# U rows interleaved hi and lo, the first two groups run block by block, the repeating product as one rounded matmul

## The diff under test

The first two groups (chunk 0 against the blocks 4 and 5, as each chunk of the first stage now begins at block 4) load, round and split their stationary tables in halves, and run together, all three passes of both for one block before the next block. `tu2`, `tu3`, the stacks and `repeat` have the order (rank, hi and lo) where they had (hi and lo, rank). The coupling is split into a rounded part and a rest in the 128 rows of `vparts`, and `ps_rep` is one matmul of rounded operands. In a tile, ScalarE rounds `h2T` before the mixing matrix, and both engines split the late rows (`ud_hi`, `ud_lo`) after it; the mixing matrix's transfers are issued ahead of `load_md`; the product with `udb` stands behind the two other products of `h2T`; the last output store is in three parts; the warm-up has 14 matmuls for 17. The diff, cut to its core (renamed views and semaphore counts left out):

```diff
-    GROUPS = [(c, s) for c in D_CHUNKS for s in M0_BLOCKS + [B0_BLOCK]]
+
+    TOGETHER, HALF_KB = 2, KB // 2
+    M0_FIRST = M0_BLOCKS[HALF_KB:] + M0_BLOCKS[:HALF_KB]
+    GROUPS = [(c, s) for c in D_CHUNKS for s in M0_FIRST + [B0_BLOCK]]
...
+    def stats(g):
+
+        return g - TOGETHER + 1
+
+    def slot_loads(g):
+
+        return g // RING + (1 if g % RING >= TOGETHER else 0)
+
+    def halves(g, h):
+
+        return h * TOGETHER + g + 1
...
-    tu2 = nc.dram_tensor("tu2", (NE2, 2, RANK, D), F32R, kind="Internal").ap()
-    tu3 = nc.dram_tensor("tu3", (NE3, 2, RANK, D), F32R, kind="Internal").ap()
+    tu2 = nc.dram_tensor("tu2", (NE2, RANK, 2, D), F32R, kind="Internal").ap()
+    tu3 = nc.dram_tensor("tu3", (NE3, RANK, 2, D), F32R, kind="Internal").ap()
...
-        repeat = sb("repeat", [2 * BR, BT, 2, RANK, 2])
+        repeat = sb("repeat", [4 * BR, BT, RANK, 2, 2], F32R)
+        vsum = sb("vsum", [2 * BR, BR])
+        vparts = sb("vparts", [4 * BR, BR], F32R)
-        h2stack = sb("h2stack", [P, BT, 2, RANK, 2], F32R)
-        h3stack = sb("h3stack", [P, BT, 2, RANK, 2], F32R)
+        h2stack = sb("h2stack", [P, BT, RANK, 2, 2], F32R)
+        h3stack = sb("h3stack", [P, BT, RANK, 2, 2], F32R)
...
-                    sp.dma_start(table[e * n:(e + 1) * n, part, :, h * HALF:(h + 1) * HALF].bitcast(F32),
-                                 rst[q % 2][part][:, :].bitcast(F32)).then_inc(st_rows[q % 2], 16)
+                    rows = table[e * n:(e + 1) * n, :, part, h * HALF:(h + 1) * HALF].rearrange("a r c -> (a r) c")
+                    sp.dma_start(rows.bitcast(F32), rst[q % 2][part][:, :].bitcast(F32)).then_inc(st_rows[q % 2], 16)
...
-            load_stat(0)
-            for k in range(KB):
+            def load_half(g, h):
+                own = slice(h * HALF_KB, (h + 1) * HALF_KB)
+                sp.dma_start(sraw[g][:, own, :], stat[GROUPS[g][1]][:, own, :]).then_inc(ld_half[g][h], 16)
+
+            load_half(0, 0)
+            load_piece(0, 0)
+            load_half(1, 0)
+            for k in range(1, HALF_KB):
                 load_piece(0, k)
-            for g in range(1, RING - 1):
+            load_half(0, 1)
+            load_half(1, 1)
+            for k in range(HALF_KB, KB):
+                load_piece(0, k)
+            for g in range(TOGETHER, RING - 1):
                 load_stat(g)
             sp.dma_start(lang_sb[:, :], lang_ids[None, :].to_broadcast([P, TILES * BT])).then_inc(ld_lang, 16)
...
-                    twice = table[chosen[b]].rearrange("h r c -> (h r) c")[:, None, :].to_broadcast([2 * RANK, 2, D])
+                    twice = table[chosen[b]].rearrange("r h c -> (r h) c")[:, None, :].to_broadcast([2 * RANK, 2, D])
...
                     load_up(b, chosen2.pop(b), tu2, up2, pe_up2, ld_up2)
                     load_up(b, chosen3.pop(b), tu3, up3, pe_out[2], ld_up3)
+                if front and not at(i, 0):
+                    load_mix(f)
                 if front and not at(i, TILES - 1):
                     load_md(f + 1)
                 if back and not at(b, 0):
                     store_out(b - 1)
-                if front and not at(i, 0):
-                    load_mix(f)
-            store_out(TILES - 1)
-            sp.wait_ge(st_out, 16 * TILES)
+            for n in range(3):
+                sp.wait_ge(dve_out[n], TILES)
+                sp.dma_start(out[TILES - 1][:, OX[n]], outb[:, OX[n]]).then_inc(st_out, 16)
...
-            stat_hi(0)
-            for k in range(KB):
+            def half_hi(g, h):
+                own = slice(h * HALF_KB, (h + 1) * HALF_KB)
+                if h == GROUPS[g][1] // HALF_KB:
+                    act.wait_ge(pool_stat, stat_adds(g))
+                else:
+                    act.wait_ge(ld_half[g][h], 16)
+                round_to(st[g][hi][:, own, :], sraw[g][:, own, :]).then_inc(act_half, 1)
+
+            half_hi(0, 0)
+            piece_hi(0, 0)
+            half_hi(1, 0)
+            for k in range(1, HALF_KB):
                 piece_hi(0, k)
-            stat_hi(1)
+            half_hi(0, 1)
+            half_hi(1, 1)
+            for k in range(HALF_KB, KB):
+                piece_hi(0, k)
...
                 if front:
-                    if not at(i, TILES - 1):
-                        ud_hi(f + 1)
                     act.wait_ge(dve_diff, f + 1)
                     nc.scalar.activation(gexp[:, :], gdiff[:, :], ACT.Exp).then_inc(act_exp, 1)
                     if not at(i, TILES - 1):
                         x_hi(f + 1, 1 - par)
+                if back:
+                    act.wait_ge(pe_h2T, b + 1)
+                    round_to(h2T[:, :], ps_h2T).then_inc(act_h2T, 1)
+                if front:
                     act.wait_ge(pool_mix, f + 1)
                     if not at(i, 0):
                         act.wait_ge(pe_mix, f)
                     round_to(mix[hi][:, :], mixid[:, :]).then_inc(act_mix, 1)
-                if back:
-                    act.wait_ge(pe_h2T, b + 1)
-                    round_to(h2T[:, :], ps_h2T).then_inc(act_h2T, 1)
-                if front:
+                    if not at(i, TILES - 1):
+                        ud_hi(f + 1)
...
-            stat_lo(0)
-            for k in range(KB):
+            def half_lo(g, h):
+                own = slice(h * HALF_KB, (h + 1) * HALF_KB)
+                dve.wait_ge(act_half, halves(g, h))
+                rest(st[g][lo][:, own, :], sraw[g][:, own, :], st[g][hi][:, own, :]).then_inc(dve_half, 1)
+
+            half_lo(0, 0)
+            piece_lo(0, 0)
+            half_lo(1, 0)
+            for k in range(1, HALF_KB):
                 piece_lo(0, k)
-            stat_lo(1)
+            half_lo(0, 1)
+            half_lo(1, 1)
+            for k in range(HALF_KB, KB):
+                piece_lo(0, k)
...
-            pick = [ident[0:2 * BR, part * BR:(part + 1) * BR].rearrange("p (b r) -> p b r", b=BT)[:, :, None, :]
-                    .to_broadcast([2 * BR, BT, 2, RANK]) for part in (hi, lo)]
-            for twin in range(2):
-                nc.vector.tensor_tensor(out=repeat[:, :, :, :, twin], in0=pick[0], in1=pick[1], op=ALU.add).then_inc(dve_set, 1)
-            bands = ident[:, :].rearrange("p (b h x) -> p b h x", b=BT, h=2)
+            for first in (0, 2 * BR):
+                rows = slice(first, first + 2 * BR)
+                pick = [ident[rows, first + part * BR:first + (part + 1) * BR].rearrange("p (b r) -> p b r", b=BT)[:, :, :, None]
+                        .to_broadcast([2 * BR, BT, RANK, 2]) for part in (hi, lo)]
+                for twin in range(2):
+                    nc.vector.tensor_tensor(out=repeat[rows, :, :, :, twin], in0=pick[0], in1=pick[1], op=ALU.add).then_inc(dve_set, 1)
+            bands = ident[:, :].rearrange("p (x h e) -> p x h e", h=2, e=2)
...
-                src = ps_o[0][rows, cols][:, None, :].to_broadcast([TB, 2, RANK])
+                src = ps_o[0][rows, cols][:, :, None].to_broadcast([TB, RANK, 2])
...
                     nc.vector.tensor_copy(va[:, :], ps_ud[:, 0:BR]).then_inc(dve_va, 1)
-                    dve.wait_ge(dve_va, 2 * f + 1)
-                    nc.vector.tensor_tensor(out=va[:, :], in0=ps_ud[:, BR:2 * BR], in1=va[:, :], op=ALU.add).then_inc(dve_va, 1)
+                    dve.wait_ge(dve_va, f + 1)
+                    nc.vector.tensor_tensor(out=vparts[0:2 * BR, :], in0=ps_ud[:, BR:2 * BR], in1=va[:, :], op=ALU.add).then_inc(dve_vsum, 1)
+                    nc.vector.tensor_tensor(out=vsum[:, :], in0=ps_ud[:, BR:2 * BR], in1=va[:, :], op=ALU.add).then_inc(dve_vsum, 1)
+                    dve.wait_ge(dve_vsum, 2 * f + 2)
+                    nc.vector.tensor_tensor(out=vparts[2 * BR:4 * BR, :], in0=vsum[:, :], in1=vparts[0:2 * BR, :].bitcast(F32),
+                                            op=ALU.subtract).then_inc(dve_vparts, 1)
...
                 if front:
                     gate(f)
                     if not at(i, TILES - 1):
-                        ud_lo(f + 1)
                         x_lo(f + 1, 1 - par)
                     dve.wait_ge(act_mix, f + 1)
                     rest(mix[lo][:, :], mixid[:, :], mix[hi][:, :]).then_inc(dve_mix, 1)
+                    if not at(i, TILES - 1):
+                        ud_lo(f + 1)
                 if back:
                     dve.wait_ge(pe_h3, b + 1)
                     for own in range(BT):
...
-            WARM_UP = 17
+            WARM_UP = 14
             pe.wait_ge(pool_const, 2)
             for _ in range(WARM_UP):
                 nc.tensor.matmul(ps_t[:, 0:P], ident[:, :], ident[:, :], start=True, stop=True)
 
-            for g in range(G):
-                c, s = GROUPS[g]
-                pe.wait_ge(dve_stat, g + 1)
+            def product(g, k):
+                c = GROUPS[g][0]
+                for m, (a, v) in enumerate(PASSES):
+                    last = nc.tensor.matmul(ps_g[g % BANKS][:, :], st[g % RING][a][:, k, :], mchunk[c % 2][v][:, k, :],
```

(77 more changed lines are left out.)

## The computation

```python
x = x + L0(x, itok_B_0_7)      # x W^T + 2 * top-2 gated LoRA over 8 experts, rank 16
x = x + L1(x, itok_B_0_15)     # a 64x64 mixing matrix per batch row, along the 64 tokens
x = x + L2(x, itok_B_4_50)     # (x B_req) A_req^T, rank 16, 64 adapters
x = x + L3(x, itok_B_0_23)     # x W^T + b + 2 * (x A) B, rank 16, 32 adapters
```

## Baseline

| | before |
|---|---|
| time, median of 3 runs | 966.25 us (961.8 to 968.56) |
| profiled execution: its own time, its span | 966.68 us, 964.9 us |
| PE busy | 945.7 us (98%) |
| PEld busy | 866.1 us (90%) |
| DVE busy | 486.7 us (50%) |
| ACT busy | 255.7 us (27%) |
| POOL busy | 98.3 us (10%) |
| granted TensorE clock, mean | 0.998 |
| DMA | 175.08 MB, mean 181 GB/s |

### Profiler output for the unedited kernel

How to read it: one execution, slowest core, us unless ns; L and a number is a source line. 1 busy time by engine, 2 the same in 40 slices (tenths; PEclk the granted TensorE clock), 3 DMA queues, 4 the chain that set the end, 5 groups by cost and what they waited for, 6 DMA issues and landing times.

```text
span 964.9 us, 14561 instructions
## 1 busy us (share of the span) xinstructions
PE 945.7 (98%) x5018; PEld 866.1 (90%) x5018; DVE 486.7 (50%) x1363; ACT 255.7 (27%) x524; POOL 98.3 (10%) x218
## 2 busy tenths in 40 slices
PE   8998999999999999999999999999999999999997
PEld 7876888887888889999999999999999999999996
DVE  6436444434423335556555555655565555556554
ACT  6325343333323222122212212221222122212211
POOL 1000010001001010011001001110011111001000
PEclk9999999999999999999999999999999999999999
DMA  7769676889675414654565465456545644664552
GB/s 260 228 184 323 226 253 216 277 280 289 209 234 190 154 66 130 180 166 124 170 177 151 134 182 181 126 157 169 172 125 173 181 144 125 186 180 131 157 158 88
DMA packets 92826, 175.08 MB, mean 181 GB/s; under 512 B 14161, under 2 KB 56146, under 8 KB 92754
## 3 DMA queue, kind: packets, MB, share of 16 engines
q1 hardware_dynamic: 92754, 174.17, 59.3%
HBM read 130.61 MB, written 49.81 MB: 187 GB/s over the span
## 4 chain that ended last, share of the span: by engine, by line
issue 42%; PE 35%; DMA 8%; POOL 6%; SPq 5%; DVE 2%; ACT 1%; POOLq 0%; DVEq 0%; ACTq 0%
PE ps_o L805 19%; PE ps_y L812 7%; PE ps_v L805 6%; DMA tu<-rows_lo 5%; DMA stat_raw<-stat 2%; POOL w_lo L470 2%; POOL w_hi L470 2%; PE ps_y L818 1%; POOL mixid L486 1%; SPq L302 1%; DMA mdraw<-t 1%; PE ps_o L824 1%; SPq L291 1%; POOL b_hi L479 1%; SPq L358 1%
## 5 line engine op out<-in xcount | busy, mean ns | idle before, releaser
L812 PE MATMUL ps_y<-w_hi,x_hi 128*128 128x408 f32 x768 | 272.9, 355 | 0.0
L812 PE MATMUL ps_y<-w_hi,x_lo 128*128 128x408 f32 x768 | 267.5, 348 | 0.0
L812 PE MATMUL ps_y<-w_lo,x_hi 128*128 128x408 f32 x768 | 266.8, 347 | 0.0
L812 PEld LDWEIGHTS ps_y<-w_hi,x_hi 128*128 128x128 f32 x768 | 146.3, 191 | 2.0 <-issue 0.3
L812 PEld LDWEIGHTS ps_y<-w_hi,x_lo 128*128 128x128 f32 x768 | 144.5, 188 | 0.1
L812 PEld LDWEIGHTS ps_y<-w_lo,x_hi 128*128 128x128 f32 x768 | 144.2, 188 | 0.2
L611 DVE TENSOR_TENSOR stat_lo<-stat_raw,stat_hi 128x1024 fp32r<-128x1024 f32 x61 | 74.8, 1226 | 42.9 <-ACT stat_hi L503 41.9
L503 ACT ACTIVATE u2s<-mdraw 128x256 fp32r<-128x256 f32 x32 | 13.4, 418 | 295.5 <-DMA mdraw<-t 295.5
L805 PE MATMUL ps_o<-chunk_a_hi,stat_hi 128*128 128x512 f32 x216 | 84.3, 390 | 1.9 <-DVE stat_lo L611 1.7
L805 PE MATMUL ps_o<-chunk_a_lo,stat_hi 128*128 128x512 f32 x216 | 84.1, 389 | 0.0
L805 PE MATMUL ps_o<-chunk_a_hi,stat_lo 128*128 128x512 f32 x216 | 84.1, 389 | 0.0
(11 more groups left out here) (132 smaller groups left out, 1467.3 us busy)
## 6 DMA issues: line engine op xcount, KB each, us to landing
up<-tu SPq DMA_DIRECT2D x128, 256.0 KB, 4.9
stat_raw<-stat SPq DMA_DIRECT2D x61, 512.0 KB, 5.4
mdraw<-t SPq DMA_DIRECT2D x128, 208.0 KB, 3.1
x_raw<-x SPq DMA_DIRECT2D x32, 512.0 KB, 3.8
out<-outb SPq DMA_DIRECT2D x32, 512.0 KB, 5.0
t<-md_a SPq DMA_DIRECT2D x16, 576.0 KB, 8.1
chunk_a_raw<-mov SPq DMA_DIRECT2D x24, 256.0 KB, 6.5
tu<-rows_hi SPq DMA_DIRECT2D x24, 256.0 KB
```

The lines of the kernel that those rows point to most:

```text
L812: last = nc.tensor.matmul(ps_y[n][:, 0:YB], xT[par][a][:, k, :], w[c][:, k, Y[n]], start=k == 0 and m == 0, stop=k == KB - 1 and m == len( ...
```

## Measured

The kernel now needs 2.8% less time.

| | before | after |
|---|---|---|
| time, median of 6 runs each | 966.5 us (961.8 to 968.56) | 938.5 us (938.02 to 939.2) |
| ratio, 95% interval | | 0.972 (0.9694 to 0.9746) |
| profiled execution: its own time, its span | 966.68 us, 964.9 us | 938.59 us, 936.8 us |
| PE busy | 945.7 us | 926.4 us (99%) |
| DVE, ACT, POOL busy | 486.7, 255.7, 98.3 us | 494.9, 258.7, 97.0 us |

A forecast was written before the change was run, and what follows sets the result against it. The prediction took TensorE, busy 98% of the span at full clock, as the bound. It summed savings of 2.7 + 6.4 + 2.5 + 0.4 = 12 us to 954.3 us and predicted 954.5 us, range 949 to 961.

The forecast's parts named there:

- the repeating product: In each of 32 tiles, the slot of about 0.45 us shrinks by 0.2 us once rounded in one pass, 6.4 us in all.
- the start: First two groups' 48 products, run together block by block, begin near 7.4 us and end by 18.6, about 2.7 us less.
- the wait for h2T: TensorE's five waits in the tiles, 2.7 us; rounding h2T before the mixing matrix, with its transfer issued earlier, takes 2.5 off.
- the tail: At the end, the last store in three parts starts partly under the additions, despite the second adapter's delay: 0.4 us off.
- The way to the slower side: VectorE splits late rows ahead of h3 stack and hgT; with a late mixing matrix, 0.5 us a tile, 16 us: 970 us.

## Looking back

### Why the prediction was wrong

The forecast was 954.5 us, the measured time is 938.5 us: a gain of 28 us where 12 were summed. Its direction held, its size did not. The main cause of the measured outcome is in two stages. Before the tiles, TensorE no longer waits for stationary tables, as the stores of U rows finish fast enough: with the old order of the U tables put back alone the changed kernel took 16.2 us more, and with the new order alone the kernel before got 7.4 us shorter ahead of the tiles. In the tiles, 18.6 us are gained: the repeating product (which spreads the coupling of two adapters over the rows of the stacks) costs 0.40 us a tile less, and the new order of the helpers' work keeps this saving from turning into waits.

**The order of the U tables was left out of the sum. This is the step that failed first.** The prediction named four places where time could go (the start, the repeating product, the wait for h2T, the tail). The order of the U tables was not among them, so it stood in the sum at nothing, with no reason given. But a store's destination used to be walked as 8 adapters, then 16 ranks, and is now one dimension of 128 rows. With nothing but the old order put back, the changed kernel took 954.67 us for 938.5, with 13.9 us of waits before the tiles, 12.2 of them behind the start; with the same old tables and the store walked 16 ranks first, it took 938.41 us. So the outermost dimension of a store decides, not where the rows lie. This fits the Trainium skill, "DMA: Bandwidth & Descriptors", section "Why a DMA increments its semaphore by 16 and not by 1": the number of DMA engines that a transfer uses is the largest one up to 16 that divides the outermost dimensions of both sides, which would be 8 for the old stores and 16 for the new. The runs show the effect of 8 against 16 on the time; which engines a store used, no trace here shows.

How slow stores become TensorE's wait: a load of U rows waits for the store two units back, and the stationary tables stand behind it, in the transfer queue and in ScalarE's turn. Two stores of the kernel before landed 6.5 and 7.2 us after their issue. A unit of U rows took 7.3 to 8.5 us, the group of 24 products that it accompanies 5.44 us, so the queue fell behind until, from 60 us on, TensorE waited for stationary tables (2.76 us at 75 us). With fast stores a unit takes 5 us and the queue waits for TensorE instead. The waits were on the page of waits before (4.0 us in four and 2.8 in one); 1.67 of them were taken for the start, and where the rest came from wasn't asked.

**The repeating product was sized at 0.2 us a tile and is 0.40.** Its slot was read as 0.45 us, and the rounded product beside it lasts 0.18. From the first product of h2T to hg's transpose 1.01 us passed and 0.61 pass. With the short product with udb (32 columns) in its old place between the wide products of h2T and the repeating product rounded, the time is 0.61 too; so the whole 0.40 us is the price of two unrounded records over one rounded. Over 32 tiles this is 12.8 us, twice the 6.4 of the forecast. The slot and the neighbour's duration gave half of what the stream of products gave back.

**The wait for h2T was sized about right; what the new order does for hgT was missed.** The named waits for h2T fell from 2.7 us to 0.4, where 2.5 were taken off. But the intervals of the tiles exceeded their shortest by 6.8 us in all, and do by 0.9: 5.9 us, also with waits for hgT's rest (the lower part of hg transposed, which VectorE makes) and gaps that no row names. More important, the saving of the repeating product hangs on the order. Count from the tile's mark, VectorE's first operation on the coupling product. In the kernel before, hgT's rest began at 11.2 us in the median tile and took 0.29 us: ready at 11.5, needed at 11.6. The traces show why VectorE was that late: ScalarE split the late rows first and waited for their transfer until 4.8 us, so the gate's exponential began at 5.4; VectorE, which waited 101 us for it in 31 tiles, went on at 5.7 and worked without a pause until hgT's rest in all tiles but one. It never waited for the mixing matrix. With the new order the exponential begins at 2.2 us, and hgT's rest is there at 10.2.

A tile 0.4 us shorter needs hgT's rest at 11.2 us. So with the rounded product alone in the kernel before, the tiles became only 4.0 us shorter (960.44 us in all), and with the old order of ScalarE, VectorE and the queue put back in the changed kernel they became 17.2 us longer (956.24 us), 10.9 of it between hg's transpose and the first product of hgT. That the late rows' place is the part of the order that matters is read from the traces; the three parts were not put back one by one.

**The start was sized at 2.7 us and gave less.** The first product came at 6.4 us, a microsecond before the forecast, but then waited 1.57 us for the second moving block, and both groups ended at 19.5 us for 18.6. The changed kernel with the old start took 939.21 us, 0.7 more. In the traces the stage before the tiles gained 1.8 us beyond the stores' 7.4, but that remainder also holds the difference from run to run: the first mark of the changed kernel and of four versions of it with the new start and fast stores lies between 345.0 and 345.9 us.

**The tail** was put at 0.4 us and gave 0.3. **The way to the slower side**, late rows split ahead of the h3 stack so that TensorE waits in every tile, did not come about: its condition was a late mixing matrix, and GpSimd's sum for it begins 1.9 us after the mark, where it was 6.6, and over 4 us before ScalarE gets to it.

The terms now: stores 7.4 us, rest of the stage before the tiles 1.8, repeating product 12.8, irregular waits of the tiles 5.9, tail 0.3; 28.2 us against 28.1 in the spans. The first is measured alone, by the marks; by the medians it was 5.6 us. The repeating product and the tiles' waits can't be had singly. Nor do the parts add: put back one at a time in the changed kernel, the stores, the unrounded product, the order and the start cost 16.2, 9.7, 17.7 and 0.7 us, 44.3 in all for a gain of 28. Why the old stores cost 16.2 us in the changed kernel and 7.4 in the kernel before is settled only in part. In the profile of the changed kernel with the old stores, TensorE's waits behind the start are 12.2 us, against 5.6 in the kernel before, and two stretches at half the granted clock cost some 3.4 us more, an estimate; why the waits are longer there is open. With the old stores, that stage also varied in the kernel before.

### What to carry to other kernels

When a layout changes, look at the outermost dimension that each transfer walks, even if bytes and runs stay the same: 8 against 16 was worth 16 us here. Follow a wait of the busiest engine back through the queue to the loop that is slower than it (7.3 us or more a unit against 5.44 us a group), since a shortfall that repeats has a cause. When the busy engine's work per tile shrinks, compare when each of its operands is ready with when it will be needed: 0.1 us of slack turned most of a 0.4 us saving into waits until the helpers' order was changed as well. And look at what stands at the head of a helper's queue: work that waits for a late transfer held up an exponential that was needed sooner. Last, put parts back singly before giving each a price, as they need not add up.

### What the runs showed of the hardware that was not expected

- Stores of 256 KB with an outermost dimension of 8 held the loop of U rows at 7.3 us or more; with 16 outermost, to the same addresses, 5 us, landing in 4.1 us in the median.
- The unrounded product (64 rows, 32 columns, two records of 0.28 us) cost 0.40 us more in the stream than the rounded one with 128 rows and 32 columns, when it followed wide products, and 0.30 us more when it followed another short one.
- With the old stores put back in the changed kernel, the granted clock fell to 0.50 from 63 to 66 us and from 80 to 83 us, each time behind a wait of TensorE of 2.4 or 2.7 us. In the kernel before, a wait of 2.76 us was followed by the full clock, so a wait's length alone doesn't tell.
- The changed kernel, whose queue keeps ahead of TensorE, repeats closely: 938.02 to 939.2 us over six runs, against 961.8 to 968.56 before. With the old stores or the old tile order put back the spread grew to 949 to 958 and 955 to 961 us.
